# Spreading two float parts of the gates over the experts' rows with one matmul per choice

## The edit

A row of the wide tile is non-zero in one of its sample's four token blocks. The low part of a row is now moved 64 partitions away, to the row with the same expert of another token block, where it is written into the block columns to which it belongs and which were zero there. One wide tile then holds both parts, `SEL` adds them, and one matmul replaces two. The mask for the own block shrinks from 16 to 8 columns, two half-height operations replace each small conversion and each subtraction, and each of the two wide multiplications writes 256 columns per row instead of 512.

```diff
-C_ID = C_OWN + HS * NB
+C_ID = C_OWN + HS * 2
...
-        GTH = at("GTH", 6.03125, [P, BLK], F32R)
-        GTL = at("GTL", 6.15625, [P, BLK], F32R)
+        GTV = at("GTV", 6.03125, [P, 2, BLK], F32R)
...
-        GSH = ring("GSH", 148.5, 2, [P, HS * NB, BLK], F32R, 2)
-        GSL = ring("GSL", 152.5, 2, [P, HS * NB, BLK], F32R, 2)
+        GS = ring("GS", 148.5, 2, [P, HS * NB, BLK], F32R, 2)
...
-        own_block = cst[:, C_OWN:C_OWN + HS * NB]
+        own_block = cst[:, C_OWN:C_OWN + HS * 2]
...
-                link(nc.vector.tensor_copy(GTH[:, :], gates_t[:, :]))
-                link(rest(GTL[:, :], gates_t[:, :], GTH[:, :]))
+                low, top = slice(0, P // 2), slice(P // 2, P)
+                nc.vector.tensor_copy(GTV[low, 0, :], gates_t[low, :])
+                link(nc.vector.tensor_copy(GTV[top, 1, :], gates_t[top, :]))
+                rest(GTV[top, 0, :], gates_t[low, :], GTV[low, 0, :])
+                link(rest(GTV[low, 1, :], gates_t[top, :], GTV[top, 1, :]))
                 if n >= 2:
                     dve.wait_ge(gatet_done, n - 1)
-                for wide, narrow in ((GSH[h], GTH), (GSL[h], GTL)):
-                    last = nc.vector.tensor_tensor(wide[:, :, :], f32(narrow[:, :]).unsqueeze(1).to_broadcast([P, HS * NB, BLK]),
-                                                   own_block.unsqueeze(2).to_broadcast([P, HS * NB, BLK]), ALU.mult)
+                wide = GS[h][:, :, :].rearrange("p (j s b) t -> p j s b t", s=2, b=2)
+                own = own_block.rearrange("p (j b) -> p j b", b=2).unsqueeze(3).to_broadcast([P, HS, 2, BLK])
+                for part in range(2):
+                    last = nc.vector.tensor_tensor(wide[:, :, part], f32(GTV[:, part, :]).unsqueeze(1).unsqueeze(1).to_broadcast([P, HS, 2, BLK]), own, ALU.mult)
                 last.then_inc(gates_done, 1)
...
-                nc.tensor.matmul(GATET[:, :], SEL[:, :], GSH[n % 2][:, :, :].rearrange("p g t -> p (g t)"), start=True, stop=False)
-                nc.tensor.matmul(GATET[:, :], SEL[:, :], GSL[n % 2][:, :, :].rearrange("p g t -> p (g t)"), start=False, stop=True).then_inc(gatet_done, 1)
+                nc.tensor.matmul(GATET[:, :], SEL[:, :], GS[n % 2][:, :, :].rearrange("p g t -> p (g t)"), start=True, stop=True).then_inc(gatet_done, 1)
...
-    t[:, C_OWN:C_OWN + HS * NB] = row % BLK // E * NB + row // BLK == np.arange(HS * NB)[None, :]
+    t[:, C_OWN:C_OWN + HS * 2] = row % BLK // E * 2 + row // BLK % 2 == np.arange(HS * 2)[None, :]
```

## What the kernel has to compute

```python
def _L1_ffn_ref(x, W_base, b_base, W_router, A, B):
    xf = x.reshape(T, d_in)
    base = xf @ W_base.T + b_base
    logits = xf @ W_router.T
    rw, sel = jax.lax.top_k(logits, TOP_K)
    rw = jax.nn.softmax(rw, axis=-1)
    onehot = jax.nn.one_hot(sel, NUM_EXPERTS, dtype=rw.dtype)
    w = jnp.einsum('tk,tke->te', rw, onehot)
    h = jnp.einsum('td,erd->ter', xf, A)
    lora = jnp.einsum('ter,te,eor->to', h, w, B) * SCALING
    return (base + lora).reshape(bs, seq, -1)
```

## Baseline

| quantity | before |
|---|---|
| time, median of 3 runs | 302.99 us (302.44 to 303.61) |
| the profiled execution's own time | 303.66 us |
| its span in the profile | 301.8 us |
| TensorE matmul busy | 296.7 us, 98% |
| VectorE busy | 205.6 us, 68% |
| ScalarE busy | 151.3 us, 50% |
| granted TensorE clock | 1.0 |

### Profiler output for the unedited kernel

The page is one execution under the profiler, slowest core; times in us unless marked ns, Lnnn a source line. Parts: engine busy times, 40 slices in busy tenths (PEclk is TensorE's granted clock), DMA queues, the critical chain, the costliest instruction groups (busy, mean ns, idle before and its releaser), DMA issues.

```text
span 301.8 us, 4224 instructions
## 1 busy us (share of the span) xinstructions
PE 296.7 (98%) x1388; PEld 244.6 (81%) x1388; DVE 205.6 (68%) x396; ACT 151.3 (50%) x271; POOL 8.6 (3%) x21
## 2 busy tenths in 40 slices
PE   8999999999999999999999999999999999999995
PEld 6788887888888888888888878888889986888784
DVE  1579899736666575857646467865677959738764
ACT  4479958515455666455455355734614765122210
POOL 1400000000000000000000000000000000000000
PEclk9999999999999999999999999999999999999999
DMA  6836523441332304031012665500000000000016
GB/s 163 265 108 172 163 59 123 93 122 51 90 92 48 124 17 127 14 123 35 18 37 72 211 273 208 209 3 2 0 0 2 0 1 2 0 0 0 1 38 242
DMA packets 13575, 24.97 MB, mean 83 GB/s; under 512 B 2994, under 2 KB 6466, under 8 KB 13170
## 3 DMA queue, kind: packets, MB, share of 16 engines
q1 hardware_dynamic: 12722, 22.37, 23.3%
q0 software_dynamic: 832, 2.34, 3.0%
HBM read 21.42 MB, written 2.10 MB: 78 GB/s over the span
## 4 chain that ended last, share of the span: by engine, by line
PE 87%; DMA 4%; DVE 3%; ACT 2%; issue 1%; SPq 1%; POOL 0%; ACTq 0%
PE bank L1195 24%; PE bank L1196 23%; PE bank L1197 23%; DMA XF<-in_x 4%; PE bank L1437 4%; PE bank L1215 3%; PE bank L1438 2%; PE bank L1268 2%; PE bank L1267 2%; DVE act L840 1%; PE bank L1209 1%; PE bank L1449 1%; PE bank L1210 1%; PE bank L1450 1%; PE bank L1289 1%
## 5 line engine op out<-in xcount | busy, mean ns | idle before, releaser
L1195 PE MATMUL bank<-PH,WSH 128*128 128x512 f32 x88 | 34.7, 395 | 0.3 <-ACT bank L384 0.2
L1196 PE MATMUL bank<-PL,WSH 128*128 128x512 f32 x88 | 34.5, 392 | 0.0
L1197 PE MATMUL bank<-PH,WSL 128*128 128x512 f32 x88 | 34.3, 390 | 0.0
L1195 PE MATMUL bank<-TXH,WSH 128*128 128x512 f32 x64 | 25.0, 391 | 0.0
L1196 PE MATMUL bank<-TXL,WSH 128*128 128x512 f32 x64 | 25.0, 391 | 0.0
L1197 PE MATMUL bank<-TXH,WSL 128*128 128x512 f32 x64 | 24.9, 389 | 0.0
L1195 PEld LDWEIGHTS bank<-PH,WSH 128*128 128x128 f32 x88 | 16.6, 188 | 4.0 <-ACT bank L384 0.6
L1197 PEld LDWEIGHTS bank<-PH,WSL 128*128 128x128 f32 x88 | 16.5, 188 | 3.6
L447 ACT ACTIVATE sil<-bank 128x512 f32<-128x512 f32 x22 | 12.8, 594 | 12.1 <-PE bank L1215 12.1
L1196 PEld LDWEIGHTS bank<-PL,WSH 128*128 128x128 f32 x88 | 16.6, 188 | 2.7
L384 ACT ACTIVATE PH<-XF 128x512 fp32r<-128x512 f32 x16 | 9.3, 624 | 18.3 <-PE bank L1197 11.6
(11 more groups left out here) (235 smaller groups left out, 758.8 us busy)
## 6 DMA issues: line engine op xcount, KB each, us to landing
wd_raw<-in_w_dn SPq DMA_DIRECT2D x22, 256.0 KB, 2.9
w_raw<-in_w_gu SPq DMA_DIRECT2D x9, 512.0 KB, 3.5
out_t<-XF SPq DMA_DIRECT2D x8, 256.0 KB, 2.2
v_raw<-in_l_v SPq DMA_DIRECT2D x1, 1792.0 KB, 7.1
s_raw<-in_l_s SPq DMA_DIRECT2D x1, 1536.0 KB, 6.5
b_raw<-in_b_gu SPq DMA_DIRECT2D x88, 16.0 KB, 1.7
BGU<-BGU POOLq DMA_DIRECT2D x9, 128.0 KB, 2.2
XF<-in_x SPq DMA_DIRECT2D x4, 256.0 KB, 5.5
```

The lines of the kernel that those rows point to most:

```text
L1195: nc.tensor.matmul(bank, wh, mh, start=start, stop=False, skip_group_check=True)
L1196: nc.tensor.matmul(bank, wh, ml, start=False, stop=False, skip_group_check=True)
L1197: return nc.tensor.matmul(bank, wl, mh, start=False, stop=stop, skip_group_check=True)
```

## On the chip

New time over old: 0.9968, so close to no change.

The changed kernel takes 301.91 us (median of 22 runs, 301.42 to 302.55) against 302.93 us before: ratio 0.9968, 95% interval 0.9960 to 0.9976, that is 0.73 to 1.21 us less. The profiled execution took 302.36 us.

A forecast was written before the change was run, and what follows sets the result against it. The prediction took TensorE to bound the last 40 us. Four matmuls removed, 0.91 us, plus 0.1 us from a shorter wait made 1.0 us off 302.99: 302.0 us, between 301.2 and 302.8.

The forecast's parts named there:

- The price of one matmul: In the four spreads, each removed matmul saves its 0.23 us step in the chain of waits; four save 0.91 us.
- VectorE's shorter choice matters at one wait only: VectorE's 0.3 us less per choice counts only at TensorE's 279.30 us wait for logits; other choices have slack.
- What the wait would do: TensorE's 0.27 us wait at 279.30 shrinks by some 0.1 us: TensorE arrives 0.46 us earlier, VectorE 0.53 us.
- the 0.23 us from the first spread: VectorE's stretch hangs on a bank snapshot behind the first spread alone, so it comes 0.23 us earlier from that.
- the halved expansions: VectorE's expansions, half as wide, start 0.34 us apart instead of 0.61 us; the pair saves 0.53 us per choice.
- the two additional small operations: On VectorE before the expansions, two more small operations cost some 0.1 us each, leaving 0.3 us less per choice.
- The way to the other side: Cross-half writes and four-dimensional operands lengthen the choice 0.8 us; the 279.30 wait eats the gain: 303.1 us; slower 0.03.

## Looking back

### Why the prediction was right, and which term was off

**Main cause.** The kernel became 1.02 us faster (302.93 to 301.91 us, interval 0.73 to 1.21), and of this 0.84 us are shown to come from TensorE, which bounds its last part and issues four matmuls less. With the one spreading matmul of each choice issued twice, and all else of the change kept, the kernel took 302.77 us beside 302.73 us of the kernel before (from 0.45 us less to 0.58 us more): the gain was gone. With it issued nine times, each of the 32 more cost 0.226 us (308.9 us). With the matmul of the low parts left out of the kernel before, and nothing else changed, the kernel took 302.38 us beside 302.73 us, and the part from the first spread to the last VectorE operation fell from 33.12 to 32.42 us.

**The price of one matmul** was put at 0.23 us, from step to step in the chain of waits, and not at the 0.39 us that its row shows. That was right: 0.226 us measured. Four rows of 0.39 us would have made 1.56 us, over half as much again as came.

**VectorE's shorter choice matters at one wait only**, the prediction said: the one at 279.30 us for logits that VectorE reads behind the third expansion; the other choices have slack. That was right. With that wait taken away, by reading the logits earlier, the changed kernel took 301.35 us, and the part from the first spread to the last VectorE operation fell by another 0.40 us, about what the wait had cost. TensorE has a second wait in that part, of 0.28 us, which the prediction does not name: two steps take 0.73 us in both kernels (285.79 to 286.52 us before, 284.75 to 285.48 us after). It ends 0.05 to 0.06 us after ScalarE's snapshot of a bank, which begins behind a matmul of TensorE and not behind a choice:

```profile
285.53 0.60 ACT L384 ACTIVATE usnap<-bank 128x512 f32<-128x512 f32 x1 [0.40 <-PE bank L1197]
```

It was as long after the change as before, so it took no part in the difference.

**What the wait would do** is the step that failed. The wait, which the prediction read as 0.27 us, was to shrink by some 0.1 us; it grew by 0.08 us, from 0.29 to 0.37 us. Counted from the first spread, TensorE did come two matmuls earlier: 0.44 us by the starts, forecast 0.46 us. VectorE was to come 0.53 us earlier and came 0.36 us earlier: 0.81 us by the two traces, of which 0.45 us lies ahead of the first spread. Of VectorE's terms, the 0.23 us from the first spread held (0.22 us by the snapshot's starts), and so did the halved expansions, 0.53 us forecast and 0.54 us measured (277.41 to 278.62 before, 277.13 to 277.80 after; rows of 0.69 us at 512 columns and 0.42 us at 256 leave 0.15 us that does not shrink with the width, 0.16 us assumed). The mis-sized term is the two additional small operations: put at 0.1 us each, they cost 0.39 us together, since the conversions and subtractions that split the gates went from 0.44 to 0.83 us. So the choice became 0.15 us shorter and not 0.3 us.

**Why these cost so much**: an operation on 64 partitions takes as long as one on 128 (0.17 us the conversion, 0.18 us before), and the second one of a pair started only when the first had ended, 0.19 to 0.20 us after its start. Elsewhere in the same trace small operations on all 128 partitions, with no wait between them, do overlap: one of these four lasts 0.17 us, and the four together take 0.38 us, 0.07 us from one to the next:

```profile
273.45 0.38 DVE L1120 MAX8 top<-logit 128x8 f32<-128x8 f32 x4
```

The two expansions of 0.42 us, which start at the same partition, overlap by 0.08 us too. So 0.1 us each is near what such operations cost where they overlap, and 0.2 us is what they cost where one is held until the other ends. The Trainium skill, in "VectorE: DVE Perf Modes", section "Two Vector instructions with no wait between them", gives a model by which an instruction is held until all earlier ones have finished when an input or its output starts in another group of 32 partitions than in the last instruction that read or wrote the same memory. The trace agrees: the first conversion ends at 276.47 us and the second, on the upper half, starts at 276.49; the first subtraction ends at 276.89 and the second starts at 276.90. No run here set both on the same half, so that this is the reason is not shown.

**What the sum was.** The forecast was 0.91 us for the matmuls and 0.1 us for the wait, 1.0 us. From the first spread on the part fell from 33.12 to 32.28 us, by 0.84 us, which is 4 x 0.23 - 0.08. The measured 1.02 us lies closer to the forecast than this does, and that closeness is luck. The other 0.18 us stay open: 0.84 us lies inside the measured interval, and the time up to the first spread was 265.43 and 265.47 us in two kernels with the old mask of 16 columns and 264.35 to 265.23 us in four with the mask of 8, and the 0.9 us between these four are more than what would have to be explained.

**The way to the other side**, a choice 0.8 us longer because of writes across partition halves, did not come. It was right in that the small operations cost more than was put down, twice as much, but the halved expansions paid for it.

### What to carry to other kernels

On an engine that hardly rests, price a removed matmul by the step from start to start in the trace, and then look for the next wait on its way: what arrives earlier waits longer, unless the engine that releases it comes earlier by as much. Price additional small operations by the step of their like in the trace, whatever their height, and look first whether these overlap: 0.2 us here where each started behind the end of the other, 0.07 us where they overlapped. A wait can be hidden by modelled ends: compare two steps across it with two steps elsewhere.

### What the runs showed of the hardware that was not expected

The first matmul behind a wait is followed by the next after 0.33 to 0.34 us, where the usual step is 0.23 us, at all four waits for logits shown above (279.30 to 279.64, 278.49 to 278.83, 278.06 to 278.40, 279.12 to 279.45). So about 0.11 us of what such a wait costs TensorE lies behind the gap itself. In the run with the logits read early, where this wait was gone, the same step was 0.22 us (277.77 to 277.99). The longer step is not a mark of waits alone: in the kernel before it also stands behind a group of eight matmuls of 8 columns, where the program has no wait (0.32 us, 276.26 to 276.58 us). Its reason is not shown.
